# Integer weights scaled on GpSimd one stage earlier, and the rooms for keys and values cleared behind the first normalising

## The chip, the cores and the metric

The kernel runs on one core of a Trainium2 chip. The metric is the device time of one execution in microseconds. Five engines work side by side, each through its own list of instructions: TensorE (PE in the profile; its weight loads are PEld), VectorE (DVE), ScalarE (ACT), GpSimd (POOL) and SyncE (SP), which here issues transfers. They wait for one another on semaphores.

## The reference, cut to what matters

Four layers, each a gated cross-attention followed by a gated feed-forward part, on `x` of 4 batches x 512 tokens x 128 features; the attention's keys and values come from a context of 77 rows a batch. The stage that the change is about is the feed-forward part of layer 1, whose weights are integers with one common scale:

```python
def _L1_ffn_ref(x, w_gate, w_up, w_down):
    SCALE = 1.0 / 127.0
    wg = _dequant(w_gate, x.dtype)      # w_int.astype(dtype) * SCALE
    wu = _dequant(w_up, x.dtype)
    wd = _dequant(w_down, x.dtype)
    gate = jnp.einsum('bsd,hd->bsh', x, wg)
    up = jnp.einsum('bsd,hd->bsh', x, wu)
    h = jax.nn.silu(gate) * up
    return jnp.einsum('bsh,dh->bsd', h, wd)
...
x = x + jnp.tanh(g_xattn[1]) * _L1_xattn_ref(_layernorm(x), ctx_1024, ctx_1024, ...)
x = x + jnp.tanh(g_ffn[1]) * _L1_ffn_ref(_layernorm(x), ...)
x = x + jnp.tanh(g_xattn[2]) * _L2_xattn_ref(_layernorm(x), ctx_1024, ctx_1024, ...)
```

## The kernel before, in words

The layers run one after another as stages, and a barrier of all engines stands between two of them (`stage`, lines 99 to 106). `x` stays in SBUF as 16 tiles of 128 tokens, four to a batch, and so do most weights, loaded by SyncE during the first stage. Inside a stage each engine's list is written out by hand, and the order within a list is the order of the code.

Three stages matter here, in this order: the mixture stage of layer 0, the cross-attention of layer 1 (`cross_attention_halved`, line 494), and the feed-forward stage of layer 1 (`gated_units`, line 2080). The cross-attention of layer 2 follows, with the same function as that of layer 1.

An attention stage wants its keys and values laid out in block form, and the stage ahead of it prepares this beside its own work, through the class `Laid` (line 432). GpSimd clears the room for keys (line 470) and the room for values (line 473) and copies marks of the heads into the latter (line 474); each of the three counts up `cleared`. TensorE makes the products for keys and values (line 451), ScalarE keeps them (line 456, `kv_kept`), TensorE turns the values (line 462), and ScalarE keeps the turned rows (line 467, `rows_kept`). SyncE then issues 16 transfers for the keys (line 484) and 25 for the values (line 488), behind waits on `cleared`, `kv_kept` and `rows_kept`. The mixture stage does so for layer 1, the feed-forward stage for layer 2.

The feed-forward stage goes over four batches. Per batch VectorE normalises four tiles (line 2206), TensorE turns them (line 2136), and ScalarE keeps the turned tiles (line 2178). Then come three units: the gate product (line 2151), the up product (line 2153), Silu on ScalarE (line 2184), gate times up on VectorE (line 2232), and the product with the down weights, summed over the units (line 2163). TensorE's list has both products of unit 1 ahead of unit 0's down product. On VectorE the normalising of the next batch stands ahead of the multiplications of the current one:

```python
def body(b, before, more):
    if more:
        normalise(b + 1)
    for i in range(N):
        ...
        nc.vector.tensor_tensor(hidden[:, s, :], ps_u[s][:, :], act_out[:, s, :], ALU.mult)...
```

The integer weights lie in SBUF as 128x384 int32 each. At the stage's opening VectorE multiplies each by 1/127 into a float tensor of its own (line 2238), ahead of the first normalising. TensorE waits for the three (`scaled`) behind its first product for the keys (line 2128 on).

In the attention stage GpSimd's list goes by steps, one per tile with some steps of run-in and run-out: a sum that adds the gated bias to a tile of `x` (line 706), and for the tile two steps back a sum on the variance (line 710) and a power (line 712). VectorE adds the stage's result to `x` (line 676) and takes the statistics (lines 681 and 685); the latter wait for the variance sum of the tile before.

Of the kernel before, what the change touches and what calls it, by code (L numbers as in the profile page):

```python
# [13 lines left out]
F32 = mybir.dt.float32  # L14
BF16 = mybir.dt.bfloat16
I32 = mybir.dt.int32
U32 = mybir.dt.uint32
ALU = mybir.AluOpType
# [409 lines left out]
class Laid:  # L428
# [48 lines left out]

    def lay_out(self, sp):

        sp.wait_ge(self.cleared, 3)  # L480
        sp.wait_ge(self.kv_kept, 1)
        for h in range(HEADS):
            own = slice(h * HDIM, (h + 1) * HDIM)
            sp.dma_start(self.k_bd[own, :, h, :], self.kv_t[own, 0, :].rearrange("p (b k) -> p b k", b=BATCH)).then_inc(self.made, 16)
        sp.wait_ge(self.rows_kept, 1)
        for h, lo, hi in self.pieces:
            c, first = lo // P, lo - h * KEYS
            sp.dma_start(self.v_bd[lo - c * P:hi - c * P, :, c, h, 0:HDIM],
                         self.rows[first:first + hi - lo, :, h * HDIM:(h + 1) * HDIM]).then_inc(self.made, 16)
        sp.wait_ge(self.made, self.count)  # L490


def cross_attention_halved(nc, g, name, scale, gate, out_bias, weights, laid):

# [7 lines left out]
    with stage(nc) as ctx:  # L504
# [6 lines left out]
        def sem(n):  # L511
# [27 lines left out]
             "xn_made x_moved x_kept q_made q_kept scored topped shifted exped p_moved p_kept "  # L539
             "pv_made inv_made mixed_made m_moved m_kept out_made taken_out x_added bn_made "  # L540
             "mv_made var_made rstd_made centred bias_made biased").split())
        block = ctx.enter_context(nc.Block())

        turned_x, turned_m = ps_p[:, 10, :], ps_p[:, 11, :]
# [153 lines left out]
        @block.gpsimd  # L698
        def _(pool):
            nc.gpsimd.tensor_tensor(bias_gated[:, :], out_bias, gate.to_broadcast([P, D]), ALU.mult).then_inc(bias_made, 1)  # L700
            pool.wait_ge(bias_made, 1)

            def step(k, s):
                if within(k, TILES):
                    after(pool, xn_made, k + 1)
                    nc.gpsimd.tensor_tensor(g.x[:, k, :], g.x[:, k, :], bias_gated[:, :], ALU.add).then_inc(biased, 1)
                if within(k - 2, TILES):
                    t = k - 2
                    after(pool, mv_made, t + 1)
                    nc.gpsimd.tensor_tensor(g.norm[:, t, :], mv[:, :], g.zero_eps, ALU.add).then_inc(var_made, 1)  # L710
                    after(pool, var_made, t + 1)
                    nc.gpsimd.tensor_tensor(g.norm[:, t, 1:2], g.norm[:, t, 1:2], g.minus_half, ALU.pow).then_inc(rstd_made, 1)
            for k in range(-2, TILES + 2):
                step(k, k % 2)
            pool.wait_ge(rstd_made, TILES)


# [1359 lines left out]
            pool.wait_ge(rstd_made, 2)  # L2077


def gated_units(nc, g, name, gate, units, wg, wu, wd, integers, laid, next_name):  # L2080

# [5 lines left out]
    with stage(nc) as ctx:  # L2089
# [6 lines left out]
        def sem(n):  # L2096
# [16 lines left out]
         delta_moved, x_added, bn_made, mv_made, var_made, rstd_made) = map(sem, (  # L2113
             "xn_made x_moved x_kept gate_made up_made silu_made part_made summed delta_made "
             "delta_moved x_added bn_made mv_made var_made rstd_made").split())
        (scaled,) = new(nc, ctx, name + "_scaled")
        laid.begin(ctx)
        TURN_BACK, NEXT_X = 0, 2
        block = ctx.enter_context(nc.Block())
# [5 lines left out]
        @block.tensor  # L2125
        def _(pe):
            pe.wait_ge(g.loaded[next_name], g.count[next_name])
            laid.product(pe, 0, spare)
            pe.wait_ge(g.loaded[name], g.count[name])
            pe.wait_ge(scaled, 3)  # L2130

            def turn_next(b):
                pe.wait_ge(xn_made, (b + 1) * TPB)
                after(pe, x_added, b - 1)
                for j in range(TPB):
                    last = nc.tensor.transpose(turn[:, j * P:(j + 1) * P], xn[:, j, :], g.ident)
                last.then_inc(x_moved, 1)

            def turn_back(b):
                pe.wait_ge(delta_made, b + 1)  # L2140
                for j in range(TPB):
                    last = nc.tensor.transpose(turn[:, j * P:(j + 1) * P], delta[:, j * P:(j + 1) * P], g.ident)
                last.then_inc(delta_moved, 1)

            def body(b, before, more):
                pe.wait_ge(x_kept, b + 1)
                for i in range(N + 1):
                    if i < N:
                        u, s = i, i % 2
                        after(pe, silu_made, free(b, i))  # L2150
                        nc.tensor.matmul(ps_g[s][:, :], wg[:, u, :], x_t[:, b % 2, :], start=True, stop=True).then_inc(gate_made, 1)
                        after(pe, part_made, free(b, i))
                        nc.tensor.matmul(ps_u[s][:, :], wu[:, u, :], x_t[:, b % 2, :], start=True, stop=True).then_inc(up_made, 1)
                        if before and i == TURN_BACK:
                            turn_back(b - 1)
                        if more and i == NEXT_X:
                            turn_next(b + 1)
                    if i >= 1:
                        u, s = i - 1, (i - 1) % 2
                        pe.wait_ge(part_made, b * N + i)  # L2160
                        if i == 1:
                            after(pe, delta_made, b)
                        nc.tensor.matmul(sum_t[:, :], wd[:, u, :], hidden[:, s, :], start=i == 1, stop=i == N).then_inc(summed, 1)

            turn_next(0)
            laid.product(pe, 1, spare)
            body(0, False, True)
            laid.turn(pe, spare)
            for b in range(1, BATCH):
                body(b, True, b + 1 < BATCH)  # L2170
            turn_back(BATCH - 1)
# [29 lines left out]
        def _(dve):  # L2201
# [31 lines left out]
                    if before and i == TURN_BACK:  # L2233
                        add_batch(b - 1)

            dve.wait_ge(g.loaded[name], g.count[name])
            for w, ints in zip((wg, wu, wd), integers):
                nc.vector.tensor_scalar(w, ints, float(np.float32(1.0 / 127.0)), None, ALU.mult).then_inc(scaled, 1)
            normalise(0)
            every_batch(dve, body)  # L2240
            add_batch(BATCH - 1)
# [4 lines left out]

        @block.gpsimd
        def _(pool):
            laid.clear_keys()
            laid.clear_values(pool)  # L2250
            with pool.Fori(0, BATCH) as b:
                pool.wait_ge(var_made, b + 1)
                nc.gpsimd.tensor_tensor(g.norm_b[:, b, :, 1], g.norm_b[:, b, :, 1], g.minus_half.to_broadcast([P, TPB]),
                                        ALU.pow).then_inc(rstd_made, 1)
            pool.wait_ge(rstd_made, BATCH)
# [26 lines left out]
def selection():  # L2282
# [22 lines left out]
    "l1x_bk": ("l1x", D, (1,), F32),  # L2305
    "l1x_bv": ("l1x", D, (1,), F32),
    "l1x_bo": ("l1x", P, (D,), F32),
    "ffn1_wg_int": ("ffn1", D, (F1U, P), I32),
    "ffn1_wu_int": ("ffn1", D, (F1U, P), I32),
    "ffn1_wd_int": ("ffn1", P, (F1U, D), I32),  # L2310
    "l2x_wqkv": ("l2x", D, (3 * D,), F32),
    "l2x_bqkv": ("l2x", D, (3,), F32),
    "l2x_wo": ("l2x", D, (D,), F32),
# [120 lines left out]
def program(nc, arrays, out, spans):  # L2434
    with ExitStack() as ctx:
# [17 lines left out]
        with ExitStack() as span:  # L2453
            wide_space = span.enter_context(nc.sbuf_tensor("wide_space", [P, 2 * ME * MH * MD], F32))[:, :]
            room = w["moh_wp"].rearrange("p c d -> p (c d)")
            at = BATCH * CHUNKS * HEADS * (HDIM + 1)
            kv_t = room[:, at:at + 2 * BATCH * KEYS].rearrange("p (s k) -> p s k", s=2)
            at += 2 * BATCH * KEYS
            rows = room[0:KEYS, at:at + BATCH * D].rearrange("p (b d) -> p b d", b=BATCH)
            laid = Laid(nc, g, "l1x", made[0], keys(wide_space), values(room), kv_t, rows, w1)  # L2460
            mixture_of_heads(nc, g, gate(4), wide_space, laid)
            cross_attention_halved(nc, g, "l1x", HDIM ** -0.5, gate(1), w["l1x_bo"], w1, laid)
        for n in ("wg", "wu", "wd"):
            w["ffn1_" + n] = ctx.enter_context(nc.sbuf_tensor("ffn1_" + n, [P, F1U, P], F32))[:]
        with ExitStack() as span:
            k_space = span.enter_context(nc.sbuf_tensor("l2x_k_space", [P, BATCH * HK], F32))[:, :]
            v_space = span.enter_context(nc.sbuf_tensor("l2x_v_space", [P, BATCH * CHUNKS * HEADS * (HDIM + 1)], F32))[:, :]
            kv_t = span.enter_context(nc.sbuf_tensor("l2x_kv_t", [P, 2, BATCH * KEYS], F32))[:]
            rows = span.enter_context(nc.sbuf_tensor("l2x_v_rows", [KEYS, BATCH, D], F32))[:]
            laid = Laid(nc, g, "l2x", made[1], keys(k_space), values(v_space), kv_t, rows, w2)  # L2470
            gated_units(nc, g, "ffn1", gate(5), F1U, w["ffn1_wg"], w["ffn1_wu"], w["ffn1_wd"],
                        [w[f"ffn1_{n}_int"] for n in ("wg", "wu", "wd")], laid, "l2x")
            cross_attention_halved(nc, g, "l2x", HDIM ** -0.5, gate(2), w["l2x_bo"], w2, laid)
        mixture_and_last_layer(nc, g, gate(6), gate(3), gate(7))
        run_experts(nc, g, arrays["l3_experts"], gate(7), out)
# [94 lines left out]
```

## Time and profile before

| | us |
|---|---|
| runs shown: median (lowest to highest) | 1464.63 (1464.45 to 1466.9) |
| the profiled execution, its own time | 1463.84 |
| its span, first to last instruction | 1461.5 |
| mean granted TensorE clock, share of full | 0.94 |
| busy: TensorE | 1259.4 |
| busy: VectorE | 886.1 |
| busy: ScalarE | 705.5 |
| busy: GpSimd | 640.9 |

The profile is of one execution. Busy times overlap, as the engines work side by side, so they don't add up to the span. In a timeline each line gives the start, the time from the first to the last of the merged instructions, the engine, the line of the code, the operation, output and inputs, how many (x4), and in square brackets the idle time ahead of it with what ended that. All positions in time are microseconds from the span's start.

### The profile page before, as it was taken

To read this page: it belongs to the slowest core of one execution; us is meant where nothing else is said; L and a number is where in the kernel's file an instruction comes from. 1 tells how busy PE (TensorE), PEld (TensorE's weight loads), DVE (VectorE), ACT (ScalarE), POOL (GpSimd) and SP (SyncE) were. 2 spreads that over 40 slices of the span, in tenths; PEclk is the share of its full clock that TensorE was granted. 3 is DMA by queue.
4 is the path that set the end of the run, shared out by engine and by line. 5 is a ranking of instruction groups with operands and counts; after the bars stand their busy time and mean duration, and the time that the engine had idled before them with its cause. 6 is when DMAs were issued, how large, how long until landed. Compare 5 with 4: busy or idle time off the path is not lost. (4 is left out here: it accounts for less than half of the span.)

```text
span 1461.5 us, 22785 instructions
## 1 busy us (share of the span) xinstructions
PE 1259.4 (86%) x7390; PEld 872.9 (60%) x7390; DVE 886.1 (61%) x1986; ACT 705.5 (48%) x1910; POOL 640.9 (44%) x704
## 2 busy tenths in 40 slices
PE   2998899999999999969967995998889760999994
PEld 2787457547646646758834883443434320999994
DVE  5675676786786776757754774657664530344444
ACT  1554457547647646737623772245444430344430
POOL 5454571782583596432231120000556576355550
PEclk9999899999999999979978996999999985899997
DMA  6940000000000000000000000000111010878856
GB/s 227 410 168 1 0 1 2 1 1 2 1 1 1 2 0 4 8 1 2 1 7 3 2 1 1 1 1 1 48 50 56 33 30 7 321 274 284 299 214 263
DMA packets 53939, 99.65 MB, mean 68 GB/s; under 512 B 20078, under 2 KB 36178, under 8 KB 53184
## 3 DMA queue, kind: packets, MB, share of 16 engines
q1 hardware_dynamic: 42816, 84.00, 15.7%
q0 software_dynamic: 8704, 13.17, 2.7%
q8 instruction: 60, 0.98, 0.3%
q10 hardware_dynamic: 2304, 1.05, 0.2%
q14 instruction: 55, 0.45, 0.1%
HBM read 67.06 MB, written 35.23 MB: 70 GB/s over the span
## 5 line engine op out<-in xcount | busy, mean ns | idle before, releaser
L1733 PE MATMUL moh_banks<-sb_moh_wp,moh_x_t 128*128 128x512 f32 x480 | 220.6, 602 | 4.2 <-ACT wide_space L1815 3.7
L1988 DVE TENSOR_TENSOR wide_space<-moh_banks,moh_gated 128x1024 f32<-128x1024 f32 x96 | 116.9, 1218 | 57.1 <-PE moh_banks L1733 45.1
L1733 PEld LDWEIGHTS moh_banks<-sb_moh_wp,moh_x_t 128*128 128x128 f32 x480 | 86.9, 191 | 97.0 <-issue 82.8
L1300 POOL DMA_INDIRECT buffers<-mx_rows,mx_slot_u x128 | 125.3, 979 | 40.4 <-issue 40.4
L1493 DVE TENSOR_TENSOR ex_hid<-ex_ps,ex_sil 128x480 f32<-128x480 f32 x64 | 42.1, 658 | 136.5 <-PE ex_ps L1412 113.6
L1412 PE MATMUL ex_ps<-ex_x_t,ex_w 128*128 128x160 f32 x768 | 117.0, 303 | 0.5 <-DMA ex_w<-in_l_experts 0.5
L1815 ACT ACTIVATE wide_space<-moh_banks,moh_gated 128x64 f32<-128x64 f32 x384 | 83.6, 328 | 67.2 <-PE moh_banks L1733 41.6
L1978 DVE TENSOR_REDUCE moh_ntop<-moh_banks 128x1 f32<-128x512 f32 x120 | 77.1, 683 | 64.2 <-PE moh_banks L1671 63.8
L2040 POOL TENSOR_TENSOR moh_half<-moh_spread 128x640 f32<-128x640 f32 x32 | 50.3, 1582 | 134.2 <-DVE moh_spread L1970 134.2
L1412 PEld LDWEIGHTS ex_ps<-ex_x_t,ex_w 128*128 128x128 f32 x768 | 108.2, 193 | 1.0 <-DMA ex_w<-in_l_experts 0.9
L1824 ACT ACTIVATE moh_probs<-moh_banks,moh_ntop 128x512 f32<-128x512 f32 x120 | 81.6, 686 | 47.8 <-DVE moh_ntop L1978 47.8
L1525 POOL DMA_INDIRECT chosen<-ex_out,ex_rows x80 | 79.0, 988 | 31.8 <-POOL ex_pad_p L1523 18.9
L1250 DVE TENSOR_TENSOR mx_part<-mx_ps_u,mx_act_out 128x512 f32<-128x512 f32 x64 | 44.1, 690 | 76.6 <-PE mx_ps_u L931 40.5
L1042 ACT ACTIVATE mx_act_out<-mx_ps_g 128x512 f32<-128x512 f32 x80 | 47.1, 594 | 85.6 <-PE mx_ps_g L929 85.5
L2062 POOL TENSOR_TENSOR moh_total<-moh_total,wide_space 128x512 f32<-128x512 f32 x64 | 84.2, 1316 | 7.1
L1282 POOL TENSOR_TENSOR norm<-norm,consts 128x4 f32<-128x4 f32 x8 | 8.2, 1031 | 165.6 <-DVE norm L1170 147.0
L1684 PE MATMUL moh_banks<-consts,moh_probs 128*128 128x128 f32 x512 | 70.1, 279 | 2.4 <-DVE wide_space L1988 1.6
L967 PE MATMUL mx_sum_t<-mx_hidden,sb_moe_wd 128*128 128x512 f32 x136 | 72.1, 612 | 0.0
L929 PE MATMUL mx_ps_g<-mx_x_t,sb_moe_wg 128*128 128x512 f32 x136 | 71.3, 607 | 0.0
L1843 ACT COPY moh_p_t<-moh_banks 128x512 f32<-128x512 f32 x128 | 68.7, 597 | 4.1 <-PE moh_banks L1684 4.1
L1671 PE MATMUL moh_banks<-moh_k_t,moh_q_t 64*128 64x256 f32 x480 | 68.9, 401 | 1.8 <-ACT moh_probs L1824 1.8
L931 PE MATMUL mx_ps_u<-mx_x_t,sb_moe_wu 128*128 128x512 f32 x136 | 70.3, 599 | 0.0
(384 smaller groups left out, 2922.8 us busy)
## 6 DMA issues: line engine op xcount, KB each, us to landing
ex_w<-in_l_experts SPq DMA_DIRECT2D x64, 576.0 KB, 6.8
chosen<-zero_rows SPq DMA_DIRECT2D x16, 512.0 KB, 15.4
ex_w<-chosen SPq DMA_DIRECT2D x16, 512.0 KB, 9.0
buffers<-no_tokens SPq DMA_DIRECT2D x10, 772.0 KB, 23.9
ex_rows<-buffers SPq DMA_DIRECT2D x16, 482.5 KB, 4.0
sb_moh_wp<-in_moh_wp SPq DMA_DIRECT2D x1, 3840.0 KB, 18.0
buffers<-mx_rows,mx_slot_u POOLq DMA_INDIRECT x128, 2.4
chosen<-ex_out,ex_rows POOLq DMA_INDIRECT x80, 3.5
```

The source lines that it names most:

```text
L929: nc.tensor.matmul(ps_g[s][:, :], wg[:, u, :], xs, start=True, stop=True).then_inc(gate_made, 1)
L931: nc.tensor.matmul(ps_u[s][:, :], wu[:, u, :], xs, start=True, stop=True).then_inc(up_made, 1)
L967: nc.tensor.matmul(sum_t[:, :], w["moe_wd" if b < BATCH else "l3_wd"][:, u, :], hidden[:, (k - 1) % 2, :], start=i == 0, stop=i == n - 1). ...
L1300: nc.gpsimd.indirect_dma_start(g.buffers[:, :], bass.IndirectOffsetOnAxis(ap=slot_u[:, s, j, k:k + 1], axis=0), rows[:, s, j, k, :], None, ...
L1412: last = nc.tensor.matmul(bank[s][:, c, :], w[:, e % RING, first + c, :], x_t[:, q % 2, i * CAP:(i + 1) * CAP], start=True, stop=True)
L1525: nc.gpsimd.indirect_dma_start(g.chosen[:, :], bass.IndirectOffsetOnAxis(ap=rows[:, q % RG, n, D:D + 1].bitcast(U32), axis=0), out[:, n, : ...
L1733: nc.tensor.matmul(banks[:, e, :], x_t[:, b % 2, j, :], w["moh_wp"][:, kind * ME + e, :], start=True, stop=True).then_inc(projected, 1)
L1815: last = nc.scalar.mul(prod[:, m % 2, 0, h * MD:(h + 1) * MD], banks[:, 0, h * MD:(h + 1) * MD], gated[:, j, 1 if kind == 0 else 0, h, 0:1])
L1824: nc.scalar.activation(probs[:, u % 4, :], score_bank(u)[:, :], ACT.Exp, bias=ntop[:, u % 4:u % 4 + 1], accum_out=sums[:, q, h:h + 1]).the ...
L1978: nc.vector.tensor_reduce(ntop[:, u % 4:u % 4 + 1], score_bank(u)[:, :], AX.X, ALU.max, negate=True).then_inc(topped, 1)
L1988: nc.vector.tensor_tensor(prod[:, s, e:e + width, :].rearrange("p e (h d) -> p e h d", h=MH), banks[:, e:e + width, :].rearrange("p e (h d ...
L2062: nc.gpsimd.tensor_tensor(dst, dst, prod[:, s, e, :], ALU.add).then_inc(summed, 1)
```

## The change

The integer weights are scaled by GpSimd in the cross-attention stage of layer 1, one tensor behind each of the steps 4, 6 and 8, into the same SBUF bytes read as float. The three scalings on VectorE at the opening of the feed-forward stage are gone, and so are the separate float tensors. TensorE waits for a semaphore of the whole kernel, `ffn_scaled`, in place of the stage's own. GpSimd clears the rooms for keys and values only when the first batch has been normalised. In `lay_out`, which both preparing stages use, the key transfers wait for the first part of the clearing alone, and the value transfers for all three.

```diff
     def lay_out(self, sp):
-        sp.wait_ge(self.cleared, 3)
+        sp.wait_ge(self.cleared, 1)
         sp.wait_ge(self.kv_kept, 1)
         for h in range(HEADS):
             own = slice(h * HDIM, (h + 1) * HDIM)
             sp.dma_start(self.k_bd[own, :, h, :], ...).then_inc(self.made, 16)
+        sp.wait_ge(self.cleared, 3)
         sp.wait_ge(self.rows_kept, 1)
...
-def cross_attention_halved(nc, g, name, scale, gate, out_bias, weights, laid):
+def cross_attention_halved(nc, g, name, scale, gate, out_bias, weights, laid, scale_weights=None):
...
+        SCALE_AT = (4, 6, 8)
...
             for k in range(-2, TILES + 2):
                 step(k, k % 2)
+                if scale_weights and k in SCALE_AT:
+                    scale_weights(pool, SCALE_AT.index(k))
             pool.wait_ge(rstd_made, TILES)
...
-def gated_units(nc, g, name, gate, units, wg, wu, wd, integers, laid, next_name):
+def gated_units(nc, g, name, gate, units, wg, wu, wd, laid, next_name):
...
-        (scaled,) = new(nc, ctx, name + "_scaled")
...
             laid.product(pe, 0, spare)
-            pe.wait_ge(g.loaded[name], g.count[name])
-            pe.wait_ge(scaled, 3)
+            pe.wait_ge(g.ffn_scaled, 3)
...
-            dve.wait_ge(g.loaded[name], g.count[name])
-            for w, ints in zip((wg, wu, wd), integers):
-                nc.vector.tensor_scalar(w, ints, float(np.float32(1.0 / 127.0)), None, ALU.mult).then_inc(scaled, 1)
             normalise(0)
...
         def _(pool):
+            pool.wait_ge(xn_made, TPB)
             laid.clear_keys()
             laid.clear_values(pool)
...
+            g.ffn_scaled = ctx.enter_context(nc.semaphore("ffn_scaled"))
+            def scale_weights(pool, i):
+                ints = w[("ffn1_wg", "ffn1_wu", "ffn1_wd")[i]]
+                pool.wait_ge(g.loaded["ffn1"], g.count["ffn1"])
+                nc.gpsimd.tensor_scalar(ints.bitcast(F32), ints, float(np.float32(1.0 / 127.0)), None, ALU.mult).then_inc(g.ffn_scaled, 1)
             mixture_of_heads(nc, g, gate(4), wide_space, laid)
-            cross_attention_halved(nc, g, "l1x", HDIM ** -0.5, gate(1), w["l1x_bo"], w1, laid)
-        for n in ("wg", "wu", "wd"):
-            w["ffn1_" + n] = ctx.enter_context(nc.sbuf_tensor("ffn1_" + n, [P, F1U, P], F32))[:]
+            cross_attention_halved(nc, g, "l1x", HDIM ** -0.5, gate(1), w["l1x_bo"], w1, laid, scale_weights)
...
-            gated_units(nc, g, "ffn1", gate(5), F1U, w["ffn1_wg"], w["ffn1_wu"], w["ffn1_wd"],
-                        [w[f"ffn1_{n}_int"] for n in ("wg", "wu", "wd")], laid, "l2x")
+            gated_units(nc, g, "ffn1", gate(5), F1U, *(w["ffn1_" + n].bitcast(F32) for n in ("wg", "wu", "wd")), laid, "l2x")
```

The tensors named `ffn1_wg_int`, `ffn1_wu_int` and `ffn1_wd_int` lose the `_int`.

## Rows read from the trace of the kernel before

**Rows 1.** The page: busy times; the transfers' busy tenths in 40 slices

```profile
PE 1259.4 (86%) x7390; PEld 872.9 (60%) x7390; DVE 886.1 (61%) x1986; ACT 705.5 (48%) x1910; POOL 640.9 (44%) x704
...
DMA  6940000000000000000000000000111010878856
```

**Rows 2.** Timeline of the feed-forward stage's opening, all engines

```profile
735.81 4.20 POOL L470 MEMSET l2x_k_space<- 128x4928 f32 x1 [1.04 <-POOLq L106]
735.85 1.37 PE L451 MATMUL ffn_spare<-sb_ctx_t,sb_l2x_wqkv 128*128 128x308 f32 x2 [3.21 <-PEq L106]
735.85 4.38 DVE L2238 TENSOR_SCALAR ffn_wg<-sb_ffn_wg_int 128x384 f32<-128x384 int32 x1 [1.98 <-PEq L106]
739.95 4.58 POOL L473 MEMSET l2x_v_space<- 128x5120 f32 x1
740.15 4.59 DVE L2238 TENSOR_SCALAR ffn_wu<-sb_ffn_wu_int 128x384 f32<-128x384 int32 x1
744.48 1.43 POOL L474 COPY l2x_v_space<-consts 128x640 f32<-128x640 f32 x1
744.66 1.47 DVE L2238 TENSOR_SCALAR ffn_wd<-sb_ffn_wd_int 128x384 f32<-128x384 int32 x1
746.05 1.09 DVE L2206 TENSOR_SCALAR ffn_xn<-x,norm 128x128 f32<-128x128 f32 x4
747.29 1.08 PE L2136 MATMUL ffn_turn<-consts,ffn_xn 128*128 128x128 f32 x4 [10.08 <-DVE ffn_xn L2206]
```

**Rows 3.** Timeline of the same stage, to the first batch's end

```profile
748.42 1.11 DVE L2206 TENSOR_SCALAR ffn_xn<-x,norm 128x128 f32<-128x128 f32 x4 [1.27 <-PE ffn_turn L2136]
...
752.24 0.69 DVE L2232 TENSOR_TENSOR ffn_hidden<-ffn_ps_u,ffn_act_out 128x512 f32<-128x512 f32 x1 [2.71 <-PE ffn_ps_u L2153]
...
753.68 1.02 PE L2163 MATMUL ffn_sum_t<-ffn_hidden,ffn_wd 128*128 128x512 f32 x2
...
758.85 1.02 PE L2151 MATMUL ffn_ps_g<-ffn_x_t,ffn_wg 128*128 128x512 f32 x2
```

**Rows 4.** Costliest groups of VectorE: busy, mean ns of one | idle before

```profile
L2206 DVE TENSOR_SCALAR ffn_xn<-x,norm 128x128 f32<-128x128 f32 (+1 forms) x16 | 4.6, 342 | 1.3 <-PE ffn_turn L2136 1.3
...
L1504 DVE TENSOR_SCALAR ex_out<-ex_ps_y,ex_w_col,tanh 128x128 f32<-128x128 f32 x48 | 19.7, 410 | 12.0 <-PE ex_ps_y L1428 12.0
```

**Rows 5.** Timeline of the mixture stage

```profile
491.26 1.54 POOL L2043 TENSOR_TENSOR moh_half<-moh_half 128x640 f32<-128x640 f32 x1
...
492.32 0.58 DVE L1940 TENSOR_SCALAR moh_kept<-moh_rank 128x160 f32<-128x160 f32 x1
```

**Rows 6.** Timeline of TensorE in a later stage

```profile
1093.01 0.61 PE L936 MATMUL mx_ps_c<-mx_comb_t,pick 96*128 96x512 bf16 x1 [2.80 <-DVE mx_hidden L1254]
```

**Rows 7.** Windows: us, busy time of each engine, granted clock, DMA share, GB/s

```profile
751.00:752.00 1.00, 1.00 (x4) 0.49 (x3) 0.00 (x0) 0.86 (x2) 0.00 (x0) 0.86 0.10 18
...
1092.00:1093.00 1.00, 0.00 (x0) 0.00 (x0) 0.97 (x3) 0.00 (x0) 0.69 (x2) 0.81 0.17 60
1096.00:1097.00 1.00, 1.00 (x4) 0.52 (x3) 0.00 (x0) 0.00 (x0) 0.69 (x2) 0.99 0.25 90
```

**Rows 8.** Timeline of the cross-attention stage of layer 1

```profile
664.79 0.55 POOL L712 TENSOR_TENSOR norm<-norm,consts 128x1 f32<-128x1 f32 x1
...
669.04 0.34 DVE L676 SCALAR_TENSOR_TENSOR x<-l1x_delta,tanh,x 128x128 f32<-128x128 f32 x1
...
675.24 0.18 DVE L685 BATCH_NORM_AGGREGATE l1x_mv<-l1x_bn 128x2 f32<-128x6 f32 x1
```

**Rows 9.** Timeline of GpSimd at the mixture stage's end

```profile
627.69 2.76 POOL L2075 TENSOR_TENSOR norm<-norm,consts 128x15 f32<-128x15 f32 x1
```

**Rows 10.** Timeline of SyncE's issues, two stages

```profile
577.23 12.31 SPq L484 DMA_DIRECT2D wide_space<-sb_moh_wp  x16
745.94 11.66 SPq L484 DMA_DIRECT2D l2x_k_space<-l2x_kv_t  x16
...
759.70 21.51 SPq L488 DMA_DIRECT2D l2x_v_space<-l2x_v_rows  x25
```

More of the change, by code:

```diff
@@ L2307 @@
     "l1x_bo": ("l1x", P, (D,), F32),
-    "ffn1_wg_int": ("ffn1", D, (F1U, P), I32),
-    "ffn1_wu_int": ("ffn1", D, (F1U, P), I32),
-    "ffn1_wd_int": ("ffn1", P, (F1U, D), I32),
+    "ffn1_wg": ("ffn1", D, (F1U, P), I32),
+    "ffn1_wu": ("ffn1", D, (F1U, P), I32),
+    "ffn1_wd": ("ffn1", P, (F1U, D), I32),
     "l2x_wqkv": ("l2x", D, (3 * D,), F32),
@@ L2503 @@
     "l1x_bo": ("l1x", P, (D,), F32),
-    "ffn1_wg_int": ("ffn1", D, (F1U, P), I32),
-    "ffn1_wu_int": ("ffn1", D, (F1U, P), I32),
-    "ffn1_wd_int": ("ffn1", P, (F1U, D), I32),
+    "ffn1_wg": ("ffn1", D, (F1U, P), I32),
+    "ffn1_wu": ("ffn1", D, (F1U, P), I32),
+    "ffn1_wd": ("ffn1", P, (F1U, D), I32),
     "l2x_wqkv": ("l2x", D, (3 * D,), F32),
@@ L2537 @@
         "l1x_bo": np.broadcast_to(a["L1_xattn_bo"], (P, D)),
-        "ffn1_wg_int": columns(a["L1_ffn_w_gate"]),
-        "ffn1_wu_int": columns(a["L1_ffn_w_up"]),
-        "ffn1_wd_int": rows(a["L1_ffn_w_down"]),
+        "ffn1_wg": columns(a["L1_ffn_w_gate"]),
+        "ffn1_wu": columns(a["L1_ffn_w_up"]),
+        "ffn1_wd": rows(a["L1_ffn_w_down"]),
         "l2x_wqkv": a["L2_xattn_W_qkv"],
```

## The prediction

> **What bounds the kernel now.** I read the page first. TensorE is busy for 86% of the span [rows 1], so a change is worth most where TensorE stands still. The waits of the feed-forward stage then name its one long standstill, and the timeline shows where it comes from [rows 2]. The stage opens at 735.8. GpSimd clears the room for keys (4.20 us), then the room for values (4.58), then writes the head marks into it (1.43). VectorE scales the three integer weights meanwhile, and here is the thing to see: an instruction of 384 elements takes 4.38, 4.59 and 1.47 us, and each ends 0.21 to 0.22 us after one of GpSimd's ends (740.23 after 740.01, 744.74 after 744.53, 746.13 after 745.91). The work is the 0.2 us; the rest is waiting until GpSimd lets go. The first normalising, which TensorE needs for its first transposes, stands behind them at 746.05, and the transposes start at 747.29 after 10.08 us of idleness.
>
> **What the change removes.** The three scalings leave VectorE and the clearing waits for the first normalising, so nothing stands ahead of that: it starts at 735.85 instead of 746.05 and ends 1.09 later, at 736.94. TensorE is busy with the product for the keys until 737.22 (735.85 + 1.37), so the transposes start at about 737.25, 10.04 us earlier. If all that follows moved along, 10.0 us would be gained.
>
> **What takes most of it back.** GpSimd now begins to clear where VectorE reaches the normalising of the second batch, and on VectorE that one stands ahead of the first multiplication of gate and up: four instructions at 748.42, the multiplication at 752.24 [rows 3]. Moved by 10.04, the four begin at 738.38. GpSimd has begun at 737.09 (the normalising ends at 736.94, and TensorE's start behind the same event came 0.15 later). The question is whether a normalising instruction waits for GpSimd as the scalings did. It has the same operation, from SBUF to SBUF. With two scalars per partition and 128 elements it takes 342 ns from SBUF, and 410 where it reads PSUM [rows 4]. The scalings do 384 elements in 0.21 us, 0.55 ns an element, so 128 take 70 ns; at half that rate they would take 140, and the 68 ns between the two rows are just that difference. So from SBUF this instruction runs at the scalings' rate, and I take it to be blocked as they are. Another of the kind, of 160 elements and written at 492.32 beside a sum on GpSimd, took 0.58 us and ended at 492.90, 0.10 after that sum (491.26 + 1.54 = 492.80) [rows 5]. The Trainium skill, "SBUF — State Buffer", section "Who interferes with whom", says that a VectorE instruction in a two-port mode and a GpSimd instruction exclude each other for a whole instruction. The trace agrees (0.21 to 0.22 and 0.10 us behind GpSimd's ends), and the rule speaks against clearing at this place: with it the sum is the one below, without it the first rival's.
>
> Then GpSimd's instructions and VectorE's alternate as in rows 2:
> - keys cleared at 737.09 + 4.20 = 741.29, first normalising instruction done 0.22 later;
> - values cleared 4.52 us after the keys, as before (744.53 - 740.01), at 745.81, then the second instruction;
> - marks written 1.38 later, as before (745.91 - 744.53), at 747.19, the third instruction at 747.41;
> - the fourth, 0.25 later (1.09 less one of 0.34, over three), at 747.66.
>
> The first multiplication so starts at 747.66 and ends at 748.35. TensorE's work up to the first product with the down weights was done at 753.68, where that product started [rows 3]; moved by 10.04 it is done at 743.6, so the product now starts behind the multiplication, at 748.4. **That term is 5.3 us gained.**
>
> **The clock.** From 743.6 to 748.4 TensorE would be idle for 4.8 us. Where it was idle for 2.80 us before 1093.01 [rows 6], the granted clock fell to half at about 1092.6 and came back at about 1096.0 [rows 7], 3.0 us after the restart. At the opening of this stage it came back at about 751.3 (the mean of that microsecond is 0.86), 4.0 us after the restart at 747.29, and so ahead of 753.68. At half clock TensorE, which bounds the rest of the batch, loses half of the time: 1.5 to 2.0 us. Bounds: nothing if the clock holds, 3.4 if it takes twice the 3.4 us of rows 7. I take 1.75, from the two restarts that are nearest.
>
> **What costs nothing, and its cover.**
> - The scaling on GpSimd: three instructions of 384 elements, behind steps 4, 6 and 8 of the attention stage. No row has an integer source on GpSimd. The marks' copy takes 1.43 us for 640 elements [rows 2], so 0.86 by that; from below, the clearing's 0.9 ns an element gives 0.34; from above, the power takes 2.76 us for 15 elements [rows 9], so 71. I take 0.9, as a product by a constant is nearest the copy. In one such step it would start at 665.34, where the step's power ends (664.79 + 0.55), and be over by 666.3. VectorE's next instruction with two inputs in SBUF starts at 669.04 [rows 8]. Behind it on GpSimd queue a bias sum and the next variance, for which VectorE asks at 675.24: 9.9 us, less these two short sums some 9.2 of cover. With that cover gone the price is that of the slower rival. The wait for the loads is met: transfers end with the third of the 40 slices, 110 us in [rows 1].
> - SyncE's queue: the 16 key transfers are issued in 11.66 us and the 25 for values in 21.51 [rows 10]. The keys now start behind the first clearing, 741.3, and end at 753.0. The values wait for their rows, which move with TensorE's first batch, so their issue ends 1.9 to 5.3 us sooner than 781.2, as does the stage: nothing comes to wait for them. The split wait adds nothing, as all clearing is done by 747.2. The mixture stage lays out with the same function: its keys, issued from 577.23 for 12.31 us behind all clearing, can start behind the first part, some 6 us sooner (4.58 and 1.43 of rows 2). Nobody waits there: its values are issued until 611 (577.23 + 12.31 + 21.5), and that stage is still at its last powers at 627.69 [rows 9].
> - GpSimd clears 1.3 us later, counted from the stage's opening; its next task there waits for the first batch's statistics and hides that.
>
> **Sum.** -5.3 + 1.75 = -3.55 us. The profiled execution took 1463.84, so 1460.3 for such a one. It lies 0.79 below the median of the three runs, 1464.63, and on that median the forecast is 1461.1.
>
> **Rivals.**
> - *The normalising isn't blocked* (it runs one element at a time, or it gets all four through in one gap). For it: no row shows this very line beside a GpSimd instruction, and 0.34 us is short. Against: rows 4 and 5. All moves by 10.0: 1454.6. The Trainium skill, on the same page, frees a VectorE instruction with one SBUF input outside the two-port modes, which would be this case. Chance 0.13.
> - *The clock stays low through the first batch.* Its rest, from 753.68 to 758.85 [rows 3], took 5.2 us at full clock; at half it takes 5.2 more, which eats the 5.3: 1464.5. For: the restart has waits in it. Against: both restarts above. Chance 0.07.
> - *Slower: integers are slow on GpSimd.* At the power's 184 ns an element a scaling lasts 71 us, 62 beyond the cover, three times: 185 us more, about 1646. It begins to cost at 9.2 us an instruction; the kernel is slower than before from 3.55 / 3 + 9.2 = 10.4 us, 27 ns an element, and the copy takes 2.2. For: the source type is new to GpSimd here. Against: the power's source is no integer, so its price is that of its operation. Chance 0.04.
> - The change may also do less than it says through stages further on whose idle times meet the clock otherwise; that is in the scatter of the three runs, 2.5 us.
>
> **How the numbers follow.** My case has 0.76. Its own range is a gain of 5.3 to 1.9 us, 1459.3 to 1462.7, and with some 0.7 us of scatter to each side 1458.6 to 1463.4. That leaves out 0.24, so the range is drawn to the low-clock case with its scatter as well: 1458.6 to 1464.8, which holds 0.83. A measurement of this kernel can tell about 0.2%, 2.9 us, from no change. My case lies beyond it by 0.6 us only: about 0.68 of it gains more. With the unblocked case, faster is 0.76 x 0.68 + 0.13 = 0.65; slower is 0.04 and a little of the low-clock case, 0.06; the same 0.29.
>
> **What would show it.** Right, if the second normalising's first three instructions end 0.2 us behind three GpSimd instructions, the first multiplication starts 11.8 us (747.66 - 735.85) behind the first normalising, against 6.2 before, TensorE's clock is half when it goes on, and each scaling on GpSimd lasts about 0.9 us with the attention's steps unchanged. Wrong, if the four run through within 1.1 us, or a scaling lasts over 9 us.

## The result, and the profile after

The changed kernel took 1460.5 us (median of 20 runs, 1457.29 to 1467.2), against 1465.3 before (median of 20 runs, 1463.96 to 1467.87). The ratio is 0.9973, with a 95% interval of 0.9964 to 0.9983: 4.0 us less, between 2.5 and 5.3. The two medians by themselves differ by 4.8 us; differences of the whole are given by the ratio from here on. The profiled execution took 1457.43 us, with a span of 1455.2 against 1461.5.

The timeline of the feed-forward stage's opening in the changed kernel, which answers to [rows 2, 3]; line 2208 is the normalising, 2234 the multiplication of gate and up, 2165 the down product:

```profile
735.59 1.11 DVE L2208 TENSOR_SCALAR ffn_xn<-x,norm 128x128 f32<-128x128 f32 x4 [1.98 <-PEq L106]
736.76 4.20 POOL L470 MEMSET l2x_k_space<- 128x4928 f32 x1 [2.25 <-DVE ffn_xn L2208]
...
736.85 1.08 PE L2138 MATMUL ffn_turn<-consts,ffn_xn 128*128 128x128 f32 x4
...
737.98 7.59 DVE L2208 TENSOR_SCALAR ffn_xn<-x,norm 128x128 f32<-128x128 f32 x4 [1.27 <-PE ffn_turn L2138]
...
740.91 4.51 POOL L473 MEMSET l2x_v_space<- 128x5120 f32 x1
...
745.37 1.39 POOL L474 COPY l2x_v_space<-consts 128x640 f32<-128x640 f32 x1
745.49 1.27 DVE L2234 TENSOR_TENSOR ffn_hidden<-ffn_ps_u,ffn_act_out 128x512 f32<-128x512 f32 x2
...
746.22 1.12 PE L2165 MATMUL ffn_sum_t<-ffn_hidden,sb_ffn_wd 128*128 128x512 f32 x2 [2.54 <-DVE ffn_hidden L2234]
```

GpSimd's first instruction of the next stage, in the changed kernel and then in the kernel before:

```profile
783.14 0.40 POOL L702 TENSOR_TENSOR l2x_bias_gated<-sb_l2x_bo,tanh 128x128 f32<-128x128 f32 x1 [1.02 <-SPq L102]
```

```profile
790.52 0.40 POOL L700 TENSOR_TENSOR l2x_bias_gated<-sb_l2x_bo,tanh 128x128 f32<-128x128 f32 x1 [1.04 <-SPq L102]
```

The first normalising stands at the opening and takes 1.11 us; TensorE's transposes follow 1.26 us behind the opening, where they came 11.44 behind it (747.29 - 735.85). The second normalising then takes 7.59 us for four instructions that took 1.11 before: it waits for GpSimd. The multiplication starts 9.90 us behind the opening (16.39 before), the first down product 10.63 (17.83 before). The stage's length is taken from VectorE's first instruction in it to GpSimd's first of the next stage: 783.14 - 735.59 = 47.55 us; before it was 790.52 - 735.85 = 54.67, in the one profile that there is of that kernel. **The stage became 7.1 us shorter**, twice what was forecast for it, and 3.1 more than the whole by the ratio.

How the second normalising got through is seen in windows of 20 ns on that line alone. Behind each window stand its length, VectorE's busy time with the number of the line's instructions that are under way in it, the granted clock, the transfers' share and their GB/s:

```profile
738.20:738.22 0.02, 0.02 (x1) 0.50 0.00 0
738.22:738.24 0.02, 0.02 (x2) 0.50 0.00 0
741.02:741.04 0.02, 0.02 (x3) 0.50 0.00 0
741.08:741.10 0.02, 0.02 (x2) 0.50 0.00 0
741.12:741.14 0.02, 0.02 (x1) 0.50 0.00 0
741.38:741.40 0.02, 0.02 (x2) 1.00 0.00 0
745.40:745.42 0.02, 0.02 (x2) 1.00 0.33 46
745.52:745.54 0.02, 0.02 (x1) 1.00 0.03 0
745.58:745.60 0.02, 0.00 (x0) 1.00 0.00 0
```

The second instruction begins 0.24 us behind the first although the first is blocked. Behind the end of the keys' clearing (740.96) the first two end, by 741.12: three are counted where the first ends and the third begins, one where the third is alone. The third and the fourth stay until the values are cleared (745.42), and end by 745.58. Two pass at each opening, and the marks' copy holds nobody up.

TensorE's clock at its restart, in windows (length, busy time of PE, PEld, DVE, ACT and POOL, granted clock, the transfers' share, GB/s):

```profile
744.00:745.00 1.00, 0.00 (x0) 0.00 (x0) 1.00 (x2) 0.00 (x0) 1.00 (x1) 1.00 0.07 12
...
746.00:747.00 1.00, 0.78 (x2) 0.49 (x3) 0.76 (x2) 0.00 (x0) 0.76 (x1) 1.00 0.11 20
747.00:748.00 1.00, 1.00 (x3) 0.38 (x2) 0.00 (x0) 0.00 (x0) 0.00 (x0) 1.00 0.06 10
```

It stayed at its full level through 2.54 us of idleness, where [rows 7] show a fall within an idle time of 2.80.

The scaling, in the timeline of the attention stage, which answers to [rows 8]:

```profile
664.67 0.55 POOL L714 TENSOR_TENSOR norm<-norm,consts 128x1 f32<-128x1 f32 x1
...
665.29 1.18 POOL L2467 TENSOR_SCALAR sb_ffn_wg<-sb_ffn_wg 128x384 f32<-128x384 int32 x1
...
675.11 0.18 DVE L687 BATCH_NORM_AGGREGATE l1x_mv<-l1x_bn 128x2 f32<-128x6 f32 x1
```

A scaling lasts 1.18 us, 3.1 ns an element, and the statistics that would feel a delay come at 675.11, at the same distance from the step's power as before. SyncE's transfers moved up and keep their length [rows 10]; those of the mixture stage's keys are issued from 571.16 instead of 577.23, the 6 us sooner that were forecast:

```profile
741.00 11.66 SPq L484 DMA_DIRECT2D l2x_k_space<-l2x_kv_t  x16
752.77 21.51 SPq L489 DMA_DIRECT2D l2x_v_space<-l2x_v_rows  x25
```

### The profile page after: what moved, and what is told of

It is laid out like the page before. It is cut to its first block and busy times, and to the rows that moved or that the text cites. A ratio compares the mean times of both kernels' runs of the same rounds, so it can differ in the third digit from the quotient of the medians.

```text
span 1455.2 us, 22789 instructions
## 1 busy us (share of the span) xinstructions
PE 1261.2 (87%) x7390; PEld 873.4 (60%) x7390; DVE 882.2 (61%) x1983; ACT 705.7 (48%) x1910; POOL 644.4 (44%) x707
```

## The experiments

In e2 to e4 two theories stand against each other. A: the clearing on GpSimd is what VectorE waited for, and in the changed kernel its second normalising still does; the scaling itself is short. B: the gain is that the scaling left VectorE, and the clearing's place is of no account. "Stage" below is measured as above. The letters in the expectations of e1 and of e10 to e12 have another meaning, which is given there: A puts the spread of the times down to the clock of other stages, B to this stage.

**The changed kernel again** (e1, no edit).

> The changed kernel once more, for a second profiled execution and more times. Its 20 times went from 1457.3 to 1467.2, those of before from 1464.0 to 1467.9. Theory A (the spread is the clock): in this execution the feed-forward stage is again about 47.5 us long (735.6 to 783.1 before) unless its clock falls at the wait for the first multiplication, which would add up to 2 us; a longer execution has more time at half clock in stages further on, half a microsecond longer for each microsecond at half clock. Theory B (the spread is in the stage that was changed): the stage's length alone differs, by as much as the times do. Median near 1460.5 by both.

The profiled execution took 1456.88 us, the stage 47.55 (735.69 to 783.24), the second normalising 7.59. Eight runs had a median of 1458.88 us (1456.88 to 1463.48), ratio 0.9959 (0.9944 to 0.9973): 6.0 us less than before, 4.0 to 8.2.

**The clearing behind the second normalising** (e2).

```diff
-            pool.wait_ge(xn_made, TPB)
+            pool.wait_ge(xn_made, 2 * TPB)
             laid.clear_keys()
```

> GpSimd clears behind the second normalising instead of the first. Theory A (the clearing blocks the second normalising, as 737.98 to 745.57 for four instructions shows): these four now take 1.1 us, the first multiplication starts 6.3 us behind the stage's opening instead of 9.9, TensorE has no long wait, the stage is about 2.6 us shorter than with the change, 44.9 us, and the median about 1458. Theory B (the clearing's place is of no account, the gain is VectorE's three scalings): stage 47.5 us, median 1460.5.

Its timeline:

```profile
740.71 1.12 DVE L2208 TENSOR_SCALAR ffn_xn<-x,norm 128x128 f32<-128x128 f32 x4 [1.98 <-PEq L106]
...
743.10 1.12 DVE L2208 TENSOR_SCALAR ffn_xn<-x,norm 128x128 f32<-128x128 f32 x4 [1.27 <-PE ffn_turn L2138]
...
744.28 4.21 POOL L470 MEMSET l2x_k_space<- 128x4928 f32 x1 [4.65 <-DVE ffn_xn L2208]
...
747.35 0.69 DVE L2234 TENSOR_TENSOR ffn_hidden<-ffn_ps_u,ffn_act_out 128x512 f32<-128x512 f32 x1 [3.13 <-PE ffn_ps_u L2155]
```

The four take 1.12 us, the multiplication comes 6.64 us behind the opening, and the stage is 44.89 us (740.71 to 785.60). The median is 1455.09 us, ratio 0.9925 (0.9909 to 0.9941), 11 us less than before. The stage is what A said, B is out, and the median is 2.9 us better than A expected. The third normalising now meets the clearing (2.04 us for four that take 1.19 in the changed kernel), but TensorE doesn't wait for it.

**The clearing moved alone** (e3, and e7 a second time): the kernel before, with the wait ahead of the clearing and the split wait in `lay_out`.

```diff
         def _(pool):
+            pool.wait_ge(xn_made, TPB)
             laid.clear_keys()
```

> The clearing behind the first normalising and the split wait of the transfers alone; the scaling stays on VectorE at the stage's opening. Theory A (VectorE waited for GpSimd, the scaling itself is short): each scaling takes about 0.3 us, the three about 0.8, and all that follows stands 0.8 later than with the change: stage 48.3 us, median about 1461.3. Theory B (the gain is that the scaling left VectorE): stage near the 54.7 us of before, median about 1465.

```profile
737.38 0.36 DVE L2239 TENSOR_SCALAR ffn_wg<-sb_ffn_wg_int 128x384 f32<-128x384 int32 x1 [1.98 <-PEq L106]
...
737.92 0.35 DVE L2239 TENSOR_SCALAR ffn_wd<-sb_ffn_wd_int 128x384 f32<-128x384 int32 x1
...
740.58 8.79 DVE L2207 TENSOR_SCALAR ffn_xn<-x,norm 128x128 f32<-128x128 f32 x4 [1.27 <-PE ffn_turn L2137]
...
743.51 4.37 POOL L473 MEMSET l2x_v_space<- 128x5120 f32 x1
...
747.83 1.37 POOL L474 COPY l2x_v_space<-consts 128x640 f32<-128x640 f32 x1
749.29 1.27 DVE L2233 TENSOR_TENSOR ffn_hidden<-ffn_ps_u,ffn_act_out 128x512 f32<-128x512 f32 x2
...
750.02 2.08 PE L2164 MATMUL ffn_sum_t<-ffn_hidden,ffn_wd 128*128 128x512 f32 x2 [4.36 <-DVE ffn_hidden L2233]
```

```profile
749.00:750.00 1.00, 0.00 (x0) 0.00 (x0) 1.00 (x4) 0.00 (x0) 0.20 (x1) 0.79 0.06 10
...
752.00:753.00 1.00, 1.00 (x3) 0.48 (x2) 0.00 (x0) 0.00 (x0) 0.00 (x0) 0.50 0.06 11
753.00:754.00 1.00, 1.00 (x3) 0.40 (x3) 0.00 (x0) 0.50 (x1) 0.00 (x0) 1.00 0.11 19
```

The scalings are as A said, 0.36 us where they took 4.4 and 4.6, begun 0.27 us apart. But the stage is 51.05 us, not 48.3, and two things differ. The values' clearing took 4.37 us instead of 4.51, so VectorE did not get in between the two clearings; its first pair passed behind the values' clearing (747.88), the second behind the marks' copy, and the four took 8.79 us. And TensorE, idle for 4.36 us, found its clock at half from about 749.6 to 753.0. Against the changed kernel's 47.55 us the stage is 3.5 longer: 0.8 for the scalings, 1.2 for the longer wait (8.79 - 7.59), and an estimated 1.5, half of the 3.0 us that TensorE worked at half clock (750.02 to 753.0). Median 1462.78 us, ratio 0.9992 (0.9978 to 1.0006): no change that can be told from none, though the stage became 3.6 us shorter in this profile. The second look:

> The clearing moved alone, once more. Its first profile had no opening between the clearing of the keys and that of the values, so three GpSimd instructions stood ahead of the second normalising, its wait was 8.8 us and the clock fell at the restart: stage 51.0 us. If that opening is a matter of the execution, it may show here, and then the stage is some 48.3 us; if it is a matter of this kernel, the stage is 51 us again.

Again 8.79 us and 4.37, again an idle time of 4.50 and half clock behind it, this time until 755.95; stage 52.58 us, one run of 1468.58, the slow end of what e3's twelve runs spread over (1460.18 to 1468.84). The missing opening came in both profiles of this kernel and in none of the changed kernel's, so it looks like a matter of the kernel and not of the execution.

**The scaling moved alone** (e4): the changed kernel without the wait ahead of the clearing.

> The scaling on GpSimd one stage sooner alone; the clearing starts at the stage's opening as before. Theory A: the first normalising meets the clearing and gets through in pairs behind the clearing of keys and of values, so it ends about 8.9 us behind the opening instead of 11.3: stage some 2.3 us shorter than the 54.7 of before, median about 1463. Theory B: stage 47.5 us, median 1460.5.

```profile
735.55 4.20 POOL L470 MEMSET l2x_k_space<- 128x4928 f32 x1 [1.04 <-POOLq L106]
...
735.59 8.75 DVE L2208 TENSOR_SCALAR ffn_xn<-x,norm 128x128 f32<-128x128 f32 x4 [1.98 <-PEq L106]
...
739.69 4.51 POOL L473 MEMSET l2x_v_space<- 128x5120 f32 x1
...
744.49 1.09 PE L2138 MATMUL ffn_turn<-consts,ffn_xn 128*128 128x128 f32 x4 [7.54 <-DVE ffn_xn L2208]
```

The first normalising now takes the blocked place, 8.75 us in two pairs; TensorE waits 7.54 for it. Stage 52.08 us (2.6 less than before), median 1462.37, ratio 0.9981 (0.997 to 0.9992), as A expected.

**The clearing in pieces** (e5), to tell whether VectorE can get in between two GpSimd instructions while their list goes on (A) or must wait for the list's end (C). Each clearing is cut into four, one a batch.

```diff
-        self.nc.gpsimd.memset(self.k_bd[:, :, :, :], 0.0).then_inc(self.cleared, 1)
+        for b in range(BATCH):
+            self.nc.gpsimd.memset(self.k_bd[:, b, :, :], 0.0).then_inc(self.cleared, 1)
```

The same for the values; the counts that are waited for become 4 and 9.

> The changed kernel with each of the two clearings cut into four of a batch each (1232 and 1280 elements, some 1.1 us each), at the same place. Theory A (VectorE gets in between two GpSimd instructions, two normalising instructions at each opening): the first pair waits for the rest of the second piece, the other for one or two pieces more, so the four end 2 to 4 us after they began instead of 7.6, the stage is 45 to 46 us and the median 1455 to 1457. Theory C (GpSimd keeps the ports until its list of clearings is through): the four take 8 us or more, as with the whole pieces, and the stage stays at 47.5 us or longer.

```profile
735.37 1.12 DVE L2210 TENSOR_SCALAR ffn_xn<-x,norm 128x128 f32<-128x128 f32 x4 [1.98 <-PEq L106]
736.54 4.46 POOL L471 MEMSET l2x_k_space<- 128x1232 f32 x4 [2.25 <-DVE ffn_xn L2210]
...
737.76 3.40 DVE L2210 TENSOR_SCALAR ffn_xn<-x,norm 128x128 f32<-128x128 f32 x4 [1.27 <-PE ffn_turn L2140]
...
740.95 4.63 POOL L475 MEMSET l2x_v_space<- 128x1280 f32 x4
...
742.08 0.69 DVE L2236 TENSOR_TENSOR ffn_hidden<-ffn_ps_u,ffn_act_out 128x512 f32<-128x512 f32 x1 [0.93 <-PE ffn_ps_u L2157]
```

The same GpSimd work at the same place holds the four up for 3.40 us instead of 7.59, and TensorE's first down product no longer waits. Stage 44.97 us, median 1455.55, ratio 0.9934 (0.9918 to 0.995). C is out.

Not every opening is used, though. The pieces of the keys, and two windows on the normalising:

```profile
L471 POOL MEMSET l2x_k_space<- x4: 1124/1126/1265, 736.5 to 739.7; 128x1232 f32 x4
```

```profile
738.74:738.76 0.02, 0.02 (x2) 0.50 0.00 0
739.86:739.88 0.02, 0.02 (x3) 0.50 0.00 0
```

In windows of 20 ns the second piece ends at 738.74, the third at 739.80 and the fourth at 741.01. Two normalising instructions wait at the second's end and don't get in: they pass behind the third piece, and the other two behind the fourth. The fourth piece is the one of 1265 ns (shortest, median and longest stand before the first comma), so GpSimd was held up by 0.14 us where VectorE passed and not at the opening before.

**The late clearing with the scaling on VectorE** (e6): e3 with `2 * TPB` in its wait.

> The clearing behind the second normalising, and the scaling left on VectorE at the stage's opening, as in the kernel before. Theory A (the scaling unhindered costs three times 0.27 us): the stage is 44.9 + 0.8 = 45.7 us, the median some 0.8 us above the 1455.1 of the late clearing with the scaling on GpSimd. Theory B (the scaling on GpSimd is worth more): 47 us or more, median 1458 or more.

```profile
736.01 0.36 DVE L2239 TENSOR_SCALAR ffn_wg<-sb_ffn_wg_int 128x384 f32<-128x384 int32 x1 [1.98 <-PEq L106]
...
736.82 1.11 DVE L2207 TENSOR_SCALAR ffn_xn<-x,norm 128x128 f32<-128x128 f32 x4
...
739.21 1.11 DVE L2207 TENSOR_SCALAR ffn_xn<-x,norm 128x128 f32<-128x128 f32 x4 [1.27 <-PE ffn_turn L2137]
...
740.38 4.21 POOL L470 MEMSET l2x_k_space<- 128x4928 f32 x1 [5.45 <-DVE ffn_xn L2207]
```

Stage 45.36 us, median 1453.84, ratio 0.9924 (0.9907 to 0.9941). Without the clearing in its way the scaling costs 0.81 us on VectorE (736.82 - 736.01), and moving it to GpSimd is worth 0.5 us of the stage; the intervals of e2, e5 and e6 don't tell these three apart, and e6's median lies 1.3 us below e2's where A expected it 0.8 above. The ratios of e2 and e6 lie clear of the changed kernel's in e1 (0.9944 to 0.9973); e5's interval touches it, but its stage is 2.6 us shorter.

**Where the opening comes from, and where the spread of the times is** (e8 to e12). Two of these, e8 and e9, asked why VectorE gets in between the clearings with the change and not in e3; e8 and e10 to e12 are the changed kernel once more.

> The changed kernel a third time, for one more profiled execution. If the opening between the two clearings is a matter of the execution, it may be missing here: then the second normalising takes 8.8 us instead of 7.6, TensorE waits about 4 us, the clock is half at its restart and the stage some 49 to 51 us. If it is a matter of the kernel: 7.6 and 47.5 us as twice before.

> The changed kernel with three unused float tensors of the old sizes, so that the rooms for keys and values and all later tiles lie at the addresses of before. In the changed kernel VectorE gets in between the two clearings (second normalising 7.6 us, three profiles), with the clearing moved alone it doesn't (8.8 us, two profiles). Theory D (the addresses of the rooms decide): here it takes 8.8 us, TensorE waits over 4 us, its clock falls, and the stage is 50 us or more. Theory E (something else in the kernel's timing decides): 7.6 us and 47.5 us as with the change.

The edit of e9 puts three unused tensors where the float weights were:

```diff
+        for n in ("wg", "wu", "wd"):
+            ctx.enter_context(nc.sbuf_tensor("ffn1_unused_" + n, [P, F1U, P], F32))
         with ExitStack() as span:
```

> The changed kernel again, for a slow execution of it: 8 of its first 20 times were above 1461. Theory A (the spread lies in the clock of other stages): the stage is 47.5 us here too, whatever the time, and a time above 1461 comes with more time at half clock in other stages than the 157 to 164 us of the profiles so far. Theory B (the spread lies in this stage): a time above 1461 comes with a stage longer than 47.5 us.

> As the run before it: the changed kernel again, for a slow execution. Theory A: stage 47.5 us, the rest in the clock of other stages. Theory B: the stage is longer by what the time is above 1457.

> As the two runs before it: the changed kernel again, for a slow execution. Theory A: stage 47.5 us, the rest in the clock of other stages. Theory B: the stage is longer by what the time is above 1457.

What the traces showed, the stage again as above:

| run | time, us | opening | second normalising | TensorE's wait | stage |
|---|---|---|---|---|---|
| after | 1457.43 | 735.59 | 7.59 | 2.54 | 47.55 |
| e1 | 1456.88 | 735.69 | 7.59 | 2.66 | 47.55 |
| e8 | 1458.60 | 736.09 | 7.59 | 2.75 | 47.56 |
| e10 | 1458.64 | 736.26 | 7.59 | 2.43 | 47.56 |
| e11 | 1457.91 | 736.12 | 7.59 | 2.61 | 47.55 |
| e12 | 1459.65 | 737.53 | 7.59 | 2.77 | 47.55 |
| e9 | 1462.20 | 740.66 | 7.59 | 2.38 | 47.55 |

Theory D (the addresses) is out by e9; what decides whether VectorE gets in at an opening stays open. None of e10 to e12 was above 1461. But e9, which does the same instructions as the changed kernel, was, and its stage is the same to a hundredth; the stage opened 5.1 us later. One window of the first attention stage, in e9 and then in the changed kernel, shows one place where it lost time:

```profile
136.00:140.00 4.00, 4.00 (x21) 3.97 (x19) 0.82 (x5) 1.53 (x5) 0.74 (x2) 0.50 0.00 0
```

```profile
136.00:140.00 4.00, 3.30 (x29) 3.00 (x27) 1.37 (x7) 1.36 (x5) 0.74 (x2) 1.00 0.01 4
```

The clock was at half in the one (0.50) and full in the other (1.00), in a stretch of code that the change doesn't touch. TensorE's first transposes of the mixture stage then came 3.1 us later (149.77 against 146.64).

## Why the prediction came out as it did

The forecast of 1461.1 us lies 0.6 from the first median and the range holds both medians, but not by its sum: the stage gained twice what was forecast, and the whole shows less than the stage. That the first median lies so near is luck: two terms missed in the same direction, and the whole shows 3.1 us less than the stage in that comparison, for which the sum has no term. Two of the signs that it named for being right did not come: the third instruction behind a third end on GpSimd, and half clock at the restart. By its steps:

- *The first normalising moves to the opening.* As forecast: transposes 10.2 us sooner, 10.04 forecast.
- *The second normalising is blocked by the clearing.* As forecast, and e2 settles it: 7.59 us with the clearing beside it, 1.12 without. The Trainium skill, "SBUF — State Buffer", section "Who interferes with whom", says that of a VectorE instruction in a two-port mode and a GpSimd instruction the one that comes second is fully blocked. The 7.59 and the 1.12 agree.
- *One instruction at each opening.* **This step failed.** I read it off the scalings of [rows 2], of which one passed at a time. Two of the shorter normalising instructions are under way while they are blocked and pass together, here, in e4 and in e5; why two of these and one of the scalings is not shown. So the four wait for two of GpSimd's three instructions, not for three. The term of 5.3 us measured 7.2 (17.83 - 10.63), and the first multiplication came 9.90 us behind the opening instead of 11.8.
- *The clock.* **This failed too**, as a consequence in part: TensorE's idle time was 2.54 us and not 4.8, and the clock held, in all six profiles of the changed kernel (2.43 to 2.77 us), so the 1.75 us weren't lost. Where the idle time was as long as forecast, in e3 and e7 (4.36 and 4.50), TensorE worked at half clock for 3.0 us behind its restart (750.02 to 753.0) and for 6.1 (749.83 to 755.95 in e7), so by an estimate 1.5 and 3.1 us were lost: near the forecast price of 1.75 and near the bound above it, 3.4. With 0.8 for the scalings and 1.2 for the longer wait that makes 3.5 and 5.1 us against the changed kernel, and the two stages are 3.5 and 5.0 longer than its.
- *Sum of the stage.* A gain of 3.55 us was forecast, 7.1 measured; both errors go the same way.
- *What costs nothing.* As forecast: the scaling hides (1.18 us against 0.9), the attention's steps keep their length, the transfers are issued by 774.3 (752.77 + 21.51), and the next stage begins at 783.
- *The whole.* Here lies what the prediction left to the scatter: of 7.1 us in the stage, the first comparison shows 4.0 (2.5 to 5.3), the second 6.0 (4.0 to 8.2), and the two profiled spans 6.3. The stage is the same to 0.01 us in all seven profiles with the change, so what sets their times apart lies in other stages. Outside this stage the span holds 1406.8 us in the one profile of before (1461.5 - 54.67) and 1407.1 to 1409.9 in the six of the changed kernel: by these the other stages were 0.2 to 3.0 us longer. That time at half clock can move an execution by 3.1 us at one place is shown by e9; that this is all that lies between the stage's gain and the whole's is not, as no execution of the changed kernel itself above 1461 us was profiled, and before only one.

Of the rivals, the unblocked normalising and slow integers on GpSimd did not come; the clock that stays low came nearest in e7, with other code and for 6.1 us.

The change's own parts: the clearing's place alone bought 3.6 us of the stage at best (2.1 in e7) and nothing sure in the whole, the scaling alone 2.6, both 7.1. The parts don't add up to the whole: in e3 and e7 the four waited behind a third GpSimd instruction and the clock fell, and in e4 the first normalising met the clearing. With the clearing behind both normalisings, moving the scaling is worth 0.5 us of the stage (e6 against e2). What was left on the table, 2.7 us of the stage (47.55 - 44.89), is the second normalising.

## What to carry to other kernels

Where VectorE and GpSimd meet over SBUF, an instruction's time in the profile is no price: the scaling's 4.6 us were 0.27. When a clearing is moved behind one instruction that it blocked, look which instruction of the same kind comes next on VectorE and put the clearing behind that too, or cut it into pieces: in e2 and e5 either made the stage 2.6 to 2.7 us shorter than the changed kernel's. A stage's gain is read from the stage, in several profiles; the whole's time mixes it with the clock of stages that have nothing to do with it.

## What the runs showed of the hardware

- Two blocked VectorE instructions of 128 elements were under way at once and passed within 0.16 us of GpSimd's end; of the scalings of 384, one passed at an opening.
- Where GpSimd's instructions stand back to back, a waiting VectorE instruction gets in between at some places and not at others. The values' clearing took 4.51 or 4.52 us with VectorE in between (the seven profiles of the table), 4.37 without (e3, e7); in e5 the first pair got in behind the third piece of the keys (739.80) and not behind the second (738.74). What decides it is open; by e9 it isn't the address of the rooms.
- A product of 384 int32 with a constant into float, in place on GpSimd, takes 1.18 us.
